# A recommendation tower: ten tables looked up by one-hot products instead of eleven, with a deeper ring of columns

## The diff under test

- Table 9 (1250 rows, ten chunks) moves from the one-hot products to the gathers: 10 tables and 82 chunks a group on TensorE, 17 rows and 34 gathers a group on GpSimd.
- The gathers go in nine batches of four or two (`RB`) in place of eight of four. The ninth holds the seventeenth row of both tiles.
- The ring holds 24 columns in place of 16. VectorE starts two units ahead and makes a third one in the score stage (step C).
- Broadcast ids are held for eight units in place of four, and raw tables for six in place of three; the three more lie where the weights come later.
- The order of steps U and R is rewritten for nine batches, the first unit's columns are made before that table's low part, and the sync engine issues the ids otherwise. The gathers' descriptor scratch is set to 4096.

```diff
-ON_PE = [2, 5, 10, 11, 15, 18, 20, 21, 26, 1, 9]
+ON_PE = [2, 5, 10, 11, 15, 18, 20, 21, 26, 1]
...
-    NB = NP // 4
+    RB = [(0, 0), (0, 1), (0, 2), (0, 3), (0, 4), (1, 0), (1, 1), (1, 2), (1, 3)]
+    NB = len(RB)
...
-    RING = 16
+    RING = 24
-    NIDS = 4
-    NRAW = 3
+    NIDS = 8
+    NRAW = 6
...
-    PRO = ["U", "U", "R", "E", "U", "R", "U", "E", "R", "U", "U", "R", "E", "U", "R", "U", "E", "U", "R", "U", "R", "E", "R", "U"]
+    PRO = ["U", "U", "R", "E", "U", "R", "U", "E", "R", "U", "R", "U", "E", "U", "R", "U", "E", "R", "U", "R", "E", "R", "U", "R"]
-    BODY = [("H", 0), ("D", 0, 0, 0), ("H", 1), ("D", 0, 0, 1), ("H", 2), ("D", 0, 1, 0), ("H", 3), ("D", 0, 1, 1), ("D", 1, 0, 0),
+    BODY = [("H", 0), ("D", 0, 0, 0), ("H", 1), ("C",), ("D", 0, 0, 1), ("H", 2), ("D", 0, 1, 0), ("H", 3), ("D", 0, 1, 1), ("D", 1, 0, 0),
             ("G", 0), ("D", 1, 0, 1), ("G", 1), ("D", 1, 1, 0), ("S",), ("D", 1, 1, 1),
-            "U", "R", "U", "R", "U", "U", "R", "U", "R", "U", "U", "R", "U", "R", "U", ("Z",), "U", "R", "R", "U"]
+            "U", "R", "U", "R", "U", "R", "U", "R", "U", "R", "U", "U", "R", "U", "R", "U", ("Z",), "R", "U", "R"]
...
+        def batch(t, b):
+            return [(t, n) for n in range(4 * b, 4 * b + 4)] if b < 4 else [(tile, NP - 1) for tile in range(T)]
...
-                for t in range(T):
-                    for b in range(NB):
-                        wait(pool, rows_full, T * NB * (m - 1) + NB * t + b + 1 if m else 0)
-                        for n in range(4 * b, 4 * b + 4):
+                for i, (t, b) in enumerate(RB):
+                    wait(pool, rows_full, NB * (m - 1) + i + 1 if m else 0)
+                    for tile, n in batch(t, b):
...
             def columns(u):
-                if m == 0:
+                if m == 0 and u > 0:
                     table_low(n)
...
+                if u == 0:
+                    table_low(n)
...
             columns(0)
+            columns(1)
+            made, third = 2, False
             for step in STEPS:
-                if step[0] in "RGS":
-                    continue
-                {"U": next_columns, "D": dots_out, "Z": pairs_low, "H": hidden1_low}[step[0]](*step[1:])
+                if step[0] == "C" or step[0] == "U" and not third:
+                    columns(made)
+                    made += 1
+                third = step[0] == "C" or third and step[0] != "U"
+                {"D": dots_out, "Z": pairs_low, "H": hidden1_low}.get(step[0], lambda *_: None)(*step[1:])
...
-    nc = _bacc.Bacc("TRN2", target_bir_lowering=False, num_devices=1)
+    nc = _bacc.Bacc("TRN2", target_bir_lowering=False, num_devices=1, dynamic_dma_scratch_size=4096)
```

More of the change, by code:

```diff
@@ L99, in steps_of @@
             elif x == "R":
-                steps.append(("R", m + 1, r // NB, r % NB))
+                steps.append(("R", m + 1) + RB[r])
                 r += 1
@@ L110, in dlrm_tower @@
         STEPS += steps_of([x for x in BODY if mm < NM or x[0] in "HGS"], mm)
+    STEPS = [x for x in STEPS if x != ("C", NM - 1)]
     USE = {x: n for n, x in enumerate(x for x in STEPS if x[0] in "UR")}
@@ L135, in dlrm_tower @@
         onehot = sb("onehot", [P, RING, MACRO], f32r)
-        work = sb("work", [P, NRAW * RAW], fp32)
+        work = sb("work", [P, 3 * RAW], fp32)
         z_hi = sb("z_hi", [P, NZ, MACRO], f32r)
@@ L140, in dlrm_tower @@
         h1_lo = sb("h1_lo", [P, H1C, MACRO], f32r)
-        with nc.sbuf_tensor("emb_early", [P, MACRO, EARLY], fp32) as held:
-            emb_early = held
+        with nc.sbuf_tensor("before_weights", [P, 3 * RAW + MACRO * EARLY], fp32) as held:
+            raw_more = [held[:, n * RAW:(n + 1) * RAW] for n in range(3)]
+            emb_early = held[:, 3 * RAW:3 * RAW + MACRO * EARLY].rearrange("p (r n) -> p r n", n=EARLY)
         w1_hi = sb("w1_hi", [P, NZ, H1], f32r)
@@ L150, in dlrm_tower @@
         b2 = sb("b2", [P, H2C], fp32)
-        raw_all = [work[:, n * RAW:(n + 1) * RAW] for n in range(NRAW)]
-        raw = [ap[0:RP, :] for ap in raw_all]
+        raw = [ap[0:RP, :] for ap in [work[:, n * RAW:(n + 1) * RAW] for n in range(3)] + raw_more]
         dots = work[:, 0:NF * G].rearrange("p (b g) -> p b g", b=NF)
@@ L191, in dlrm_tower @@
         ones_done = sem("ones_done")
-        gathered = [[sem(f"gathered{t}_{b}") for b in range(NB)] for t in range(T)]
+        gathered = {(t, b): sem(f"gathered{t}_{b}") for t, b in RB}
         rows_full = sem("rows_full")
@@ L266, in load_table, with ids_upto @@
                     sp.dma_start(raw[n % NRAW][p0:p1, 0:KTS[n] * D], src[p0:p1, :]).then_inc(raw_in[n % NRAW], 16)
+            def ids_upto(u, sent=[0]):
+                while sent[0] <= min(u, len(UNITS) - 1):
+                    load_idsb(sent[0])
+                    sent[0] += 1
             load_ids(0, 1, ids_in)
[L269 to L277, removed]
+            ids_upto(0)
+            for n in range(NO):
                 load_table(n)
-                if n == NRAW:
+                ids_upto(UNIT[0, n + 1] if n + 1 < NO else UNIT[0, n] + NIDS)
+                if n == NRAW - 1:
                     load_ids(1, NM, ids_rest_in)
[L282 to L287, removed]
             def load_weights(n):
@@ L321, in send @@
                 sp.dma_start(out.rearrange("(m r) o -> m o r", m=NM)[m], y[:, :]).then_inc(y_sent, 16)
[L323 to L327, removed]
             load_weights(0)
@@ L331, in _ @@
                 products(m)
[L332 to L335, removed]
-                    if m == 0:
[L337 to L341, removed]
+                pairs(m, 0, len(PIECES))
+                if m > 0:
                     send(m - 1)
-                ids_upto(UNIT[m + 1, NO - 1] + NIDS)
+                for n in range(EARLY if m == 0 else 0, NO):
+                    if m == 0 and 1 <= n - EARLY < NW:
+                        load_weights(n - EARLY)
+                    ids_upto(UNIT[m + 1, n] + NIDS)
             products(NM - 1)
@@ L363, in _ @@
                     pool.wait_ge(ids_rest_in, 16)
-                for t in range(T):
-                    for b in range(NB):
-                        wait(pool, rows_full, T * NB * (m - 1) + NB * t + b + 1 if m else 0)
-                        for n in range(4 * b, 4 * b + 4):
[L369 to L373, removed]
+                for i, (t, b) in enumerate(RB):
+                    wait(pool, rows_full, NB * (m - 1) + i + 1 if m else 0)
+                    for tile, n in batch(t, b):
+                        f = ON_POOL[n]
+                        nc.gpsimd.indirect_dma_start(
+                            out=emb[:, tile, n, :], out_offset=None, in_=tables[f],
+                            in_offset=bass.IndirectOffsetOnAxis(ap=ids_sb[:, T * m + tile, f:f + 1], axis=0),
+                        ).then_inc(gathered[t, b], 16)
         @block.tensor
@@ L395, in turn_rows @@
                 use = USE[("R", m, t, b)]
-                pe.wait_ge(gathered[t][b], 64 * (m + 1))
+                pe.wait_ge(gathered[t, b], 16 * len(batch(t, b)) * (m + 1))
                 wait(pe, turned_out, use - NTB + 1)
-                for q in range(4):
-                    last = nc.tensor.transpose(turned[use % NTB][:, q * P:(q + 1) * P], emb[:, t, 4 * b + q, :], ident[:, :])
+                for q, (tile, n) in enumerate(batch(t, b)):
+                    last = nc.tensor.transpose(turned[use % NTB][:, q * P:(q + 1) * P], emb[:, tile, n, :], ident[:, :])
                 last.then_inc(rows_full, 1)
@@ L405, in dots_half @@
                 if q == 0 and half == 0:
-                    pe.wait_ge(turned_out, max(USE[("U", m, NO - 1)], USE[("R", m, t, NB - 1)]) + 1)
+                    pe.wait_ge(turned_out, max(USE[("U", m, NO - 1)], USE[("R", m, t, 4 if t == 0 else 3)]) + 1)
                     if m == 1 and t == 0:
@@ L468, in _ @@
             for step in STEPS:
-                if step[0] != "Z":
+                if step[0] not in "ZC":
                     {"U": onehot_unit, "R": turn_rows, "D": dots_half,
@@ L499, in rows_out @@
             def rows_out(m, t, b):
-                act.wait_ge(rows_full, T * NB * m + NB * t + b + 1)
+                act.wait_ge(rows_full, NB * m + RB.index((t, b)) + 1)
+                if b == 4:
+                    nc.scalar.copy(emb_t[:, :, NP - 1], turned[USE[("R", m, t, b)] % NTB][:, 0:MACRO]).then_inc(turned_out, 1)
+                    return
                 nc.scalar.copy(emb_t[:, t * P:(t + 1) * P, 4 * b:4 * b + 4].rearrange("d p f -> d f p"),
@@ L545, in score_out @@
                                bank[0:1, 0:MACRO].rearrange("o (s g) -> o s g", s=S)).then_inc(h_out, 1)
-            for n in range(2):
+            for n in range(3):
                 table_high(n)
             for step in STEPS:
+                if step[0] == "C":
+                    continue
                 {"U": onehot_out, "R": rows_out, "D": dots_out, "Z": pairs_high,
```

(8 more changed lines are left out.)

## The computation

```python
e = jnp.stack([tbl_0[ids[:, 0]], ..., tbl_26[ids[:, 26]]], axis=1)   # (2048, 27, 128)
dot = jnp.einsum('bnd,bmd->bnm', e, e)
z = dot.reshape(2048, 27 * 27)[:, idx]                               # pairs i < j: 351
h = jnp.concatenate([z, dense_ctx], axis=1)                          # 367
h = jnp.maximum(h @ W_top1 + b_top1, 0.0)                            # 512
h = jnp.maximum(h @ W_top2 + b_top2, 0.0)                            # 256
y = h @ W_top3
```

## Baseline

| | before |
|---|---|
| median of 3 runs | 435.78 us (434.21 to 436.54) |
| profiled execution, own time | 437.21 us |
| its span | 435.4 us |
| TensorE busy (matmuls) | 364.4 us, 84% of the span |
| VectorE busy | 274.4 us, 63% |
| ScalarE busy | 186.1 us, 43% |
| GpSimd busy | 250.5 us, 58% |
| granted TensorE clock, mean | 0.945 |

### Its profile

How to read it: one execution, slowest core, us unless ns; L and a number is a source line. 1 busy time by engine, 2 the same in 40 slices (tenths; PEclk the granted TensorE clock), 3 DMA queues, 4 the chain that set the end, 5 groups by cost and what they waited for, 6 DMA issues and landing times.

```text
span 435.4 us, 14609 instructions
## 1 busy us (share of the span) xinstructions
PE 364.4 (84%) x6336; PEld 334.9 (77%) x6336; DVE 274.4 (63%) x814; ACT 186.1 (43%) x249; POOL 250.5 (58%) x263
## 2 busy tenths in 40 slices
PE   1797885557998999979997999899998999799336
PEld 1687674556888998969896988799898989798235
DVE  4799993158654984669375964498368926682011
ACT  2364451514436452645254533644364625562112
POOL 6777777778767775577727772777557770000000
PEclk9979999788999899999999999989998999999759
DMA  7777731664327531564246522662156324300310
GB/s 179 197 201 211 192 98 53 180 152 132 87 59 208 135 94 47 177 131 105 68 151 127 118 72 71 178 137 82 47 187 142 99 56 144 89 14 5 123 35 0
DMA packets 38069, 49.88 MB, mean 115 GB/s; under 512 B 18343, under 2 KB 30119, under 8 KB 38006
## 3 DMA queue, kind: packets, MB, share of 16 engines
q1 hardware_dynamic: 28550, 31.99, 23.8%
q0 software_dynamic: 8192, 16.79, 18.3%
q10 hardware_dynamic: 1264, 0.17, 0.2%
HBM read 38.44 MB, written 10.49 MB: 112 GB/s over the span
## 4 chain that ended last, share of the span: by engine, by line
PE 56%; DMA 25%; DVE 11%; issue 4%; ACT 3%; SPq 1%; DVEq 0%
DMA idsb<-in_ids_t_dram 18%; PE turned L389 14%; PE dot_ps L416 11%; PE turned L391 11%; DVE onehot L584 8%; PE h_ps L422 6%; PE h_ps L423 4%; PE h_ps L424 4%; DMA work<-in_W_top_dram 3%; PE turned L401 3%; PE h_ps L462 2%; DMA gram<-work 1%; DVE tab_lo L562 1%; DMA work<-in_tbl_dram 1%; SPq L242 1%
## 5 line engine op out<-in xcount | busy, mean ns | idle before, releaser
L370 POOL DMA_INDIRECT emb<-in_tbl_dram,ids_sb x256 | 249.8, 976 | 107.2 <-issue 75.3
L584 DVE TENSOR_SCALAR onehot<-idsb,rowid 125x256 fp32r<-125x256 int32 x736 | 222.7, 377 | 53.9 <-DMA idsb<-in_ids_t_dram 39.7
L389 PE MATMUL turned<-onehot,tab_hi 125*128 125x256 f32 x736 | 207.0, 315 | 42.8 <-DVE onehot L584 35.6
L391 PE MATMUL turned<-onehot,tab_lo 125*128 125x256 f32 x736 | 194.7, 292 | 0.0
L389 PEld LDWEIGHTS turned<-onehot,tab_hi 125*128 125x128 f32 x736 | 147.1, 200 | 56.3 <-issue 26.1
L391 PEld LDWEIGHTS turned<-onehot,tab_lo 125*128 125x128 f32 x736 | 148.2, 201 | 0.0
L497 ACT COPY emb_t<-turned 128x256 f32<-128x256 f32 x83 | 56.9, 685 | 109.1 <-PE turned L391 109.1
L502 ACT COPY emb_t<-turned 128x512 f32<-128x512 f32 x64 | 79.3, 1277 | 0.1
L416 PE MATMUL dot_ps<-emb_t 128*27 128x27 f32 x4096 | 55.5, 194 | 9.9 <-issue 8.2
L416 PEld LDWEIGHTS dot_ps<-emb_t 128*27 128x27 f32 x4096 | 46.2, 106 | 20.7 <-issue 10.4
L422 PE MATMUL h_ps<-z_hi,w_hi 128*128 128x256 f32 (+1 forms) x96 | 30.7, 320 | 14.6 <-DVE z_lo L600 14.4
(11 more groups left out here) (29 smaller groups left out, 182.3 us busy)
## 6 DMA issues: line engine op xcount, KB each, us to landing
idsb<-in_ids_t_dram SPq DMA_DIRECT2D x88, 125.0 KB
gram<-work SPq DMA_DIRECT2D x8, 864.0 KB, 4.1
emb<-in_tbl_dram,ids_sb POOLq DMA_INDIRECT x256
work<-in_tbl_dram SPq DMA_DIRECT2D x9, 448.0 KB
gram<-work SPq DMA_DIRECT2D x8, 416.0 KB, 5.2
work<-gram SPq DMA_DIRECT2D x83, 27.0 KB
work<-in_tbl_dram SPq DMA_DIRECT2D x2, 560.0 KB
work<-in_W_top_dram SPq DMA_DIRECT2D x4, 256.0 KB, 2.7
```

Of the source, the lines that this page charges most:

```text
L370: nc.gpsimd.indirect_dma_start(out=emb[:, t, n, :], out_offset=None, in_=tables[f], in_offset=bass.IndirectOffsetOnAxis(ap=ids_sb[:, T * m ...
L389: nc.tensor.matmul(bank[:, 0:MACRO], tab_hi[0:RP, CHUNK0[n] + k, :], onehot[0:RP, c % RING, :], start=(k == 0), stop=False)
L391: nc.tensor.matmul(bank[:, 0:MACRO], tab_lo[0:RP, CHUNK0[n] + k, :], onehot[0:RP, c % RING, :], start=False, stop=(k == KTS[n] - 1)).then_ ...
L584: nc.vector.tensor_scalar(onehot[0:RP, c % RING, :], idsb[0:RP, u % NIDS, :], rowid[KTS[n]][0:RP, k:k + 1], None, ALU.is_equal).then_inc(o ...
```

## Timing with the edit

The kernel now needs 4.5% less time.

The changed kernel takes 416.28 us (median of 4 runs, 415.7 to 422.72) against 435.99 us before, measured beside each other: a ratio of 0.955, 95% interval 0.9515 to 0.9586, or 19.7 us less. One of the four, at 422.72 us, ran in a slower state of the chip, and the ratio leaves it out.

A forecast was written before the change was run, and what follows sets the result against it. TensorE was taken to bound the groups at 43.1 us each, GpSimd just under it at 42.5, and VectorE the opening. Sum: 435.8 - 20 (six groups) - 6 (opening) - 3 (second group) = 407; forecast 408 us, range 399 to 422.

The forecast's parts named there:

- the two bounds: Group period: TensorE sets it at 43.1 us; GpSimd, at 42.5 us, is second, just under, and cuts off gains beyond.
- Ten chunks less two transposes, 2.2 us a group: Lookup stage on TensorE: ten of 92 chunks go, two transposes come, 2.4 - 0.24 = 2.2 us less a group.
- I expect most of the 2.8 us of idle to go: TensorE's lookup stage: with less VectorE work, columns made beforehand and ids loaded, idle falls from 2.8 to some 1.5 us.
- Six periods of 46.4 to 43.1 us, 20 us: Six groups with a full lookup stage: each period falls from 46.4 to about 43.1 us, 20 us in all.
- GpSimd as the second bound, 42.5 us a group: Gathers on GpSimd: 34 a group at 0.95 + 0.30 us make 42.5 us, against 40 before.
- The opening is VectorE's ... 6 us: Opening: one 10-chunk unit fewer 3.1 us, its low part 1.5, waits for ids about 1.5; 6 us gained.
- The second group's short lookup stage ... gives 3 more: Second group's lookup stage, strung on ids and weights: 3 us gained.
- The way to the other side: GpSimd: smaller scratch makes 272 gathers wait, about 0.4 us more each; period 56 us, run near 500; slower 0.05.

## Afterwards

### Why the prediction was right, and where it was off

The forecast was 408 us in a range of 399 to 422; 416.3 came. The direction and the two bounds were right; the gain was 19.7 us where 28 to 29 were expected.

**Main cause.** Two things of similar size made the kernel faster. Ten chunks fewer in each group take 2.45 us off each lookup stage, and the smaller opening starts the first score stage 5.7 us earlier; with the table moved and nothing else the kernel ran at 0.9651 of before. The depth (24 columns, two to three units ahead, ids of eight units, six raw tables, a new order of loads) fills TensorE's gaps in the lookup stages: with it alone, and all eleven tables still on TensorE, a lookup stage took 27.6 us in place of 31.0, and the kernel ran at 0.9715. Which part of the depth does this was not tested.

Both together would make 0.938; the change gave 0.955. The main loss is in the changed kernel's own order. TensorE waits 2.0 to 2.5 us for the low part of the pairs at the start of the score stages of groups 3 to 7, 11.8 us in all. Two things that came with the change meet there. VectorE works two units ahead, and only one unit lies behind the step that makes that low part, so the columns of the next group's first unit stand in front of it (before, VectorE worked one unit ahead and two units lay behind the step). And the sync engine sends the ids behind all fifteen reads of pairs (before, between them), so VectorE's columns are late. Either put back near to the order of before removes the wait: with the low part one unit earlier, and the ids as late as ever, the kernel took 405.3 us, a ratio of 0.9255; with the ids between the reads, 402.6 us, a ratio of 0.9133.

**Ten chunks less two transposes, 2.2 us a group.** Right: the lookup stage shrank by 2.45 us with the table moved alone.

**"I expect most of the 2.8 us of idle to go."** Right for the columns: over groups 3 to 7 the lookup stages had 2.3 us of gaps each before, and 0.55 after, if the wait for the pairs is left out. That less work for VectorE would help here was wrong: with the table moved alone the gaps stayed at 2.3 us. The depth did it. The stretch that the prediction took for a lookup stage, 27.5 us from 176 to 203.5, is also not the whole one: by TensorE's timeline it lasts from 175.0 to 206.0 us, 31.0 us with 28.2 busy. The idle time is 2.8 us in both, so the sum did not suffer.

**Six periods of 46.4 to 43.1 us, 20 us.** Measured 17.6 us, from 46.6 to 43.7 us. (The terms themselves, 2.2 and 1.3 us, would make 42.9, or 21 us.) The sum nearly holds, but by luck: its terms cancel. The lookups proper shrank by more than I said, from 31.0 to 24.8 us. I had only counted the waits that the profile lists, while columns that come just in time also stretch the spacing of chunks from 0.24 us to 0.26 to 0.43: summed over the spacings under 0.5 us, by some 2.9 us a stage before and 1.2 after. Against that stand two terms I did not have: 2.35 us for the low part of the pairs, and 1.25 us of longer score stages. I took it that ids held for eight units would be there. They are not: VectorE waited 32.4 us for ids, against 39.7 before. With four loads of ids placed between the reads of the pairs, neither the waits for ids nor the one for the low part were left in these groups.

**GpSimd as the second bound, 42.5 us a group.** Right, and not reached by this change: with two gathers a group left out the ratio was 0.9566. It shows in the kernel with the ids loaded earlier: there TensorE waits 1.7 to 2.8 us a group for gathers in groups 5 to 7, and groups come 42.1 to 42.5 us apart. It bounds the run and not each group: with the low part of the pairs one unit earlier, TensorE never waited for gathers, and groups came as close as 41.2 us, on the lead that GpSimd had.

**"The opening is VectorE's ... 6 us. The second group's short lookup stage ... gives 3 more."** This is the step that failed: 1.7 and 0.3 us came. The opening was VectorE's before, and with the table moved alone, which gave 5.7 us. In the changed kernel TensorE's last wait there is another. ScalarE, TensorE (start, duration, engine, line; in brackets the idle before it):

```profile
53.10 1.26 ACT L473 CAST tab_hi<-before_weights 125x1280 fp32r<-125x1280 f32 x1 [2.76 <-DMA before_weights<-in_tbl_dram]
54.27 0.66 ACT L494 COPY emb_t<-turned 128x256 f32<-128x256 f32 x1
...
55.18 0.35 PE L380 MATMUL turned<-onehot,tab_hi 125*128 125x256 f32 x1 [2.69 <-DVE onehot L580]
```

The view names VectorE's columns, but VectorE had begun the unit that TensorE wanted at 51.11 us. What ended just before 55.18 us is ScalarE's copy of what TensorE had made earlier, which frees a buffer for it; and ScalarE had first waited 2.76 us for the last table to land. The change lets ScalarE round tables three ahead in place of two, so that wait stands in front of its copies. From 55.18 us to its first score stage TensorE then took 9.6 us, part of it at half clock; the kernel with the ids loaded earlier, whose opening is the same program, took 8.1 us at full clock. These 2.7 and 1.5 us make 4.2; the first score stage starts 4.0 us later than with the table moved alone (64.8 and 60.9 us). With the depth and all eleven tables, TensorE stood still for 5.2 us at the like place, and the stage started at 68.7 us. This is read from timelines; no run changed ScalarE's order or that load, so the cause is not shown by experiment. Five kernels with the changed opening started that stage at 62.6 to 65.3 us, 66.5 before: none gained the 6 us.

The second group is bound by the weights: its first product with them waits 5.7 us in the changed kernel, and their second load is sent at 90.8 us, behind all fifteen reads of pairs. Before, it stood behind five. With these loads between the reads again, that product starts at 104.2 in place of 109.5 us, and the kernel took 408.3 us, a ratio of 0.9292.

**The way to the other side.** That the smaller scratch would make gathers wait was not borne out: a gather takes 0.98 us before and after, with 0.30 us between two. The 0.4 us more for each of them had no row behind it.

### What to carry to other kernels

A deeper buffer only helps as far as its own supply is in time: after deepening a ring, look which loads refill it, and what stands before them in the issuing engine's order. And an engine that works further ahead delays everything else in its order; place what another engine will wait for (here the low part of the pairs, and it seems ScalarE's copies in the opening) ahead of work that is only stock. When a change deepens buffers and reorders loads at once, run each alone: here a part of the old order of loads, put back, took the kernel from 0.955 of before to 0.9133. When a row of "waits" is taken as the price of starving, look at the spacing too: just-in-time supply stretches it with no wait that is listed.

### What the runs showed of the hardware

TensorE can run for some 3 us at half clock after a wait of 2 to 3 us, though it is busy by then. After it had stood still for 2.48 us until 201.0 us, the granted clock fell, with a delay; the kernel after, by stretches:

```profile
200.50:202.90 2.40, 1.90 (x68) 1.76 (x72) 2.40 (x9) 0.39 (x1) 1.79 (x3) 0.93 0.57 146
202.90:206.20 3.30, 3.30 (x95) 2.98 (x87) 0.95 (x4) 0.39 (x1) 2.54 (x3) 0.53 0.58 128
206.20:208.00 1.80, 1.80 (x78) 1.67 (x73) 1.80 (x8) 0.39 (x1) 1.34 (x2) 1.00 0.24 67
```

0.53 is nearly the lower of the two levels, 1.2 of 2.4 GHz; TensorE was busy throughout that stretch. A matmul of 256 columns took 0.41 us in it, 0.28 beside it. It was alike in the score stages of groups 5 to 7, not in that of group 3, whose wait was as long (2.44 us). Of fifteen such waits of 2.0 to 2.5 us, in the changed kernel, the one with two gathers a group fewer and the one with the weights between the reads, eleven were followed by a score stage at 0.90 or 0.91 and four by one at 1.00. The kernel with ids loaded earlier, which has no such wait, was granted 1.00 through the fourth group's score stage, and 0.90 in the sixth's, behind a wait of 2.84 us for gathers. The Trainium skill, page "TensorE: Matmul & The Clock Gate", section "Part 1: The HAM clock gate", says that the share of clock pulses passed follows how busy the array has been of late; the trace agrees in part, with 0.53 behind an idle 2.48 us and 1.00 where there was none, but four waits of that kind went without.

What such a stretch costs depends on whether TensorE is what the stage waits for. In the opening, behind its last wait, it is. The same program, first in the kernel after, then in the one with ids loaded earlier:

```profile
55.20:64.80 9.60, 9.30 (x64) 9.06 (x64) 9.60 (x28) 6.08 (x9) 7.43 (x8) 0.82 0.65 149
```

```profile
54.50:62.60 8.10, 7.77 (x64) 7.55 (x64) 8.10 (x23) 6.07 (x9) 6.07 (x7) 1.00 0.64 126
```

64 matmuls took 9.6 us at a mean granted clock of 0.82, and 8.1 us at 1.00: 1.5 us for one stretch. Two more kernels with this opening took 9.6 us at 0.82, a third 8.0 at 1.00. In the score stages hardly anything of it is left: the eleven at 0.90 or 0.91 lasted 17.0 us on average, the four at 1.00, in which TensorE stood still more, 16.7. So the score stages' extra 1.25 us over the 15.7 of before is not shown to be the clock's; with the low part of the pairs one unit earlier they took 17.0 us at 1.00 throughout, with waits of 0.9 to 1.5 us for the network's low parts.
